# A mixture-of-experts decoder layer: small parameters loaded as rows and transposed on TensorE, x loaded first, expert weights loaded one expert a turn

**Profiler page.** One profiled execution on the slowest core, in us unless ns is written; L12 is line 12 of the kernel. 1 busy time (PEld: TensorE's weight loads), 2 busy tenths in 40 slices (PEclk: granted clock), 3 DMA queues, 4 the chain that ended last, 5 costly groups with the idle time before them and its releaser, 6 DMA issues. The chain is left out here.

```text
span 415.1 us, 13185 instructions
## 1 busy us (share of the span) xinstructions
PE 330.5 (80%) x3394; PEld 245.4 (59%) x3395; DVE 315.0 (76%) x1549; ACT 256.7 (62%) x747; POOL 155.8 (38%) x364
## 2 busy tenths in 40 slices
PE   1476894999999999999999989766149989988930
PEld 0353463675676666666566655444149889888830
DVE  1244873899999999999999997872637888888850
ACT  1133662677677777768767776542128888888830
POOL 8111210241442343244134223320322767676762
PEclk9998996999999999999999999985559999999975
DMA  4502395111212211111211111000121222121100
GB/s 71 120 13 51 72 335 76 46 49 40 51 46 52 51 38 53 38 45 45 48 44 42 25 33 32 23 4 12 52 73 30 56 58 58 53 55 51 46 19 0
DMA packets 39798, 21.90 MB, mean 53 GB/s; under 512 B 12732, under 2 KB 36543, under 8 KB 39760
## 3 DMA queue, kind: packets, MB, share of 16 engines
q1 hardware_dynamic: 36736, 16.85, 17.4%
q0 software_dynamic: 2304, 4.27, 3.2%
q10 hardware_dynamic: 720, 0.34, 0.3%
HBM read 12.37 MB, written 5.39 MB: 43 GB/s over the span
## 5 line engine op out<-in xcount | busy, mean ns | idle before, releaser
L727 DVE MAX8 top<-bank_s 128x8 f32<-128x64 f32 x512 | 69.9, 213 | 8.7 <-PE bank_s L987 8.6
L537 ACT ACTIVATE p_t<-bank_s 128x1024 f32<-128x1024 f32 x32 | 32.7, 1023 | 37.8 <-PE bank_s L1023 37.8
L662 ACT ACTIVATE h_t<-bank_s,b_t 128x128 f32<-128x128 f32 x160 | 43.5, 382 | 17.9 <-PE bank_s L1200 17.9
L460 POOL DMA_INDIRECT slots<-rows,slot x32 | 31.7, 991 | 56.4 <-DVE slot L837 51.5
L494 POOL DMA_INDIRECT out<-g_out,g_tok x40 | 39.7, 992 | 21.8 <-POOL g_tok L488 11.5
L445 POOL CAST parts<-top 128x16 bf16<-128x16 f32 x32 | 6.5, 202 | 104.6 <-DVE top L727 104.6
L1200 PE MATMUL bank_s<-g_ln_t,w_own 128*128 128x128 f32 x320 | 41.7, 285 | 0.7 <-DVE g_ln_t L950 0.4
L1200 PEld LDWEIGHTS bank_s<-g_ln_t,w_own 128*128 128x128 f32 x320 | 38.9, 199 | 2.8 <-issue 1.7
L733 DVE TENSOR_TENSOR out_of<-bank_s,top 128x1024 bf16<-128x1024 f32 x32 | 39.0, 1218 | 0.6
L987 PE MATMUL bank_s<-k_diag,qx_t 64*64 64x512 f32 x256 | 35.6, 626 | 3.7 <-DMA k_diag<-kx_t 3.4
L1023 PEld LDWEIGHTS bank_s<-ident,prob 128*128 128x128 f32 x256 | 28.4, 143 | 15.5 <-ACT prob L543 15.1
(11 more groups left out here) (186 smaller groups left out, 812.9 us busy)
## 6 DMA issues: line engine op xcount, KB each, us to landing
k_diag<-kx_t SPq DMA_DIRECT2D x128, 32.0 KB, 2.0
g_in<-slots SPq DMA_DIRECT2D x40, 66.0 KB, 1.8
x_in<-in_x SPq DMA_DIRECT2D x16, 128.0 KB, 2.2
c_in<-in_ctx SPq DMA_DIRECT2D x16, 128.0 KB, 2.1
w_sb<-in_L_ffn_w SPq DMA_DIRECT2D x1, 2048.0 KB, 9.5
out<-g_out,g_tok POOLq DMA_INDIRECT x40, 2.3
b_sb<-in_L_ffn_b SPq DMA_DIRECT2D x1, 512.0 KB, 5.1
slots<-rows,slot POOLq DMA_INDIRECT x32, 2.3
```

Of the source, the lines that this page charges most:

```text
L460: pool.indirect_dma_start(out=slots[:], out_offset=bass.IndirectOffsetOnAxis(ap=slot[:, u:u + 1], axis=0), in_=rows[:, u, :], in_offset=No ...
L537: act.activation(p_t[:, u].rearrange("p j q -> p (j q)"), bank_s[:, 2 * u:2 * u + 2, :].rearrange("p b n -> p (b n)"), ACT.Copy).then_inc( ...
L662: act.activation(h_t[:, u, P * k:P * k + P], bank_s[:, u, P * k:P * k + P], ACT.Relu, bias=b1_t[:, bass.ds(own[u] * FC + k, 1)]).then_inc( ...
L727: last = dve.max(top8[:, u, h, :], bank_s[:, 2 * u + h // (HEADS // 2), SEQ * (h % (HEADS // 2)):SEQ * (h % (HEADS // 2)) + SEQ])
```

**Starting point.**

| what | before |
|---|---|
| median of 3 runs | 416.96 us (415.85 to 417.61) |
| the profiled execution's own time; its span | 417.13 us; 415.1 us |
| busy: PE / DVE / ACT / POOL | 330.5 / 315.0 / 256.7 / 155.8 us |
| first stage, start of its first transposes of x | 15.77 us |
| PE and DVE busy, 0 to 15.8 us | 1.92 and 3.31 us |
| PE and DVE busy, 56 to 74 us (18 us) | 11.78 and 9.72 us |
| PE and DVE busy, 74 to 92 us (18 us) | 17.49 and 16.70 us |
| first `score` of a turn, starts in later turns | 88.19, 103.30, 117.81, 132.56 us |
| first load of all, `w_raw`, issue; median to landing | 0.78 us; 1.9 us |
| `x_in` load of 128 KB, `v_bias` load of 64 KB, issue to landing, in the first 16 us | 4.8 us, 2.7 us |
| one `k_diag` copy, issue to landing; eight of them issued in | 2.0 us; 5.2 us |
| w1 or w2 load of 2,048 KB, issue to landing | 9.5 us |

**Computes.**

```python
def attn(x, W_qkv, b_qkv, ln_w, ln_b):            # self, linear, band of 32
    q, k, v = jnp.split(x @ W_qkv + b_qkv, 3, axis=-1)
    scores = jnp.einsum('bid,bjd->bij', q, k) / np.sqrt(C * 32)
    out = jnp.einsum('bij,bjd->bid', scores * band_mask, v)
    return layer_norm(out, ln_w, ln_b)
def xattn(query, key, value, ...):                # 16 heads of 8, on the context
    q, k, v = heads(query @ Wq.T + bq), heads(key @ Wk.T + bk), heads(value @ Wv.T + bv)
    rel = jnp.einsum('bhqd,bhkd->bhqk', q, k) * scale
    threshold = jax.lax.top_k(rel, 6)[0][..., -1:]
    attn = jax.nn.softmax(jnp.where(rel < threshold, -jnp.inf, rel), axis=-1)
    return merged(jnp.einsum('bhqk,bhkd->bhqd', attn, v)) @ Wo.T + bo
def ffn(x, centroids, ln_g, ln_b, w1, b1, w2, b2):  # 8 experts, 128 -> 512 -> 128
    eid = jnp.argmax(x @ centroids.T, axis=-1)
    alpha = jax.nn.sigmoid(jnp.sum(x * centroids[eid], axis=-1, keepdims=True))
    xln = normalised(x) * ln_g[eid] + ln_b[eid]
    y = relu(xln @ w1[eid] + b1[eid]) @ w2[eid] + b2[eid]
    return x + alpha * y
x = layernorm(x + attn(x, ...))
x = layernorm(x + xattn(x, ctx, ctx, ...))
x = layernorm(x + ffn(x, ...))
```

**Modification.** x of the first pair is loaded first, then the weights of its projections. Biases, centroids and the experts' scale, shift and b1 are loaded as rows into one 61-row tile, partly on ScalarE's queue, transposed by one TensorE instruction and copied to `par_t`, of which the former tiles are now slices. GpSimd makes the constants of the first turns first and the others at its third turn. The waits of the prologue are gone: each constant or weight has a semaphore, waited for in the turn that first uses it. The transposes of the cross-attention weights, the `bo` product and the small VectorE preparations have moved into turns 0 to 4. SyncE's unrolled turns are 8 instead of 4, and the loads of w1, w2 and b2 are made one expert a turn, behind the `k_diag` copies, in the last 8 turns.

```diff
@@ -52,6 +52,10 @@
 BIG = 16384.0
 ROUNDS = EPAIRS // 2 + EXPERT_STAGES // 2
 E_BITS, R_BITS = 3, 9
+B1_AT = 3 * EXPERTS
+X_BIAS_AT = B1_AT + EXPERTS * FC
+QK_BIAS_AT = X_BIAS_AT + 3
+PARAMS = QK_BIAS_AT + 2
 LIST_STEPS = 16
...
-        g_t = sb("g_t", [P, EXPERTS])
...
+        b1_t = par_t[:, B1_AT:B1_AT + EXPERTS * FC]
+        x_bias = par_t[:, X_BIAS_AT:X_BIAS_AT + 3]
+        qk_bias = par_t[:, QK_BIAS_AT:QK_BIAS_AT + 2]
         w1_sb = sb("w1_sb", [P, EXPERTS, F])
         w2_sb = sb("w2_sb", [P, EXPERTS, FC * D])
-        b1_t = sb("b1_t", [P, EXPERTS * FC])
         b2_sb = sb("b2_sb", [P, EXPERTS, D])
...
@@ -255,6 +261,10 @@
             if not (isinstance(n, int) and n <= 0):
                 eng.wait_ge(what, n)
+        def nth(i, n):
+            return isinstance(i, int) and i == n
...
@@ -291,32 +301,15 @@
                 eng.dma_start(slots[bass.ds(row, P), :], pad_rows[:]).then_inc(padded, 16)
         KDIAG = 16 * (HEADS // 2)
-        SMALL = 16 * 13
+        PAR_IN = 16 * 8
+        LN_IN = 16 * 3
+        EXPERT_IN = 16 * 3 * EXPERTS
         block = es.enter_context(nc.Block())
         @block.sync
         def _(sp):
-            with nc.allow_non_contiguous_dma(reason="small weights by row"):
-                sp.dma_start(w_raw[:, 0, :], wq).then_inc(xw_in, 16)
-                sp.dma_start(w_raw[:, 1, :], wk).then_inc(xw_in, 16)
-                sp.dma_start(w_raw[:, 2, :], wv).then_inc(xw_in, 16)
-                sp.dma_start(w_raw[:, 3, :], wo).then_inc(xw_in, 16)
-                sp.dma_start(wqkv_sb[:], w_qkv).then_inc(small_in, 16)
-                sp.dma_start(qk_bias[:], b_qkv[0:2 * D].rearrange("(c p) -> p c", p=P)).then_inc(small_in, 16)
-                sp.dma_start(v_bias[:], b_qkv[2 * D:3 * D].unsqueeze(0).to_broadcast([P, D])).then_inc(small_in, 16)
-                sp.dma_start(ln_w_sb[:], ln_w.unsqueeze(0).to_broadcast([P, D])).then_inc(small_in, 16)
-                sp.dma_start(ln_b_sb[:], ln_b.unsqueeze(0).to_broadcast([P, D])).then_inc(small_in, 16)
-                for n, b in enumerate((bq, bk, bv)):
-                    sp.dma_start(x_bias[:, n:n + 1], b.unsqueeze(1)).then_inc(small_in, 16)
-                sp.dma_start(bo_sb[:], bo.unsqueeze(0).to_broadcast([P, D])).then_inc(small_in, 16)
-                sp.dma_start(cent_t[:], centroids.rearrange("e d -> d e")).then_inc(small_in, 16)
-                sp.dma_start(g_t[:], ffn_g.rearrange("e d -> d e")).then_inc(small_in, 16)
-                sp.dma_start(b_t[:], ffn_b.rearrange("e d -> d e")).then_inc(small_in, 16)
...
+                sp.dma_start(w1_sb[:, bass.ds(e, 1), :], w1[bass.ds(e, 1)].rearrange("e d f -> d e f")).then_inc(expert_in, 16)
+                sp.dma_start(w2_sb[:, bass.ds(e, 1), :].rearrange("p e (c d) -> p (e c) d", c=FC),
+                             w2[bass.ds(e, 1)].rearrange("e (c p) d -> p (e c) d", p=P)).then_inc(expert_in, 16)
+                sp.dma_start(b2_sb[:, bass.ds(e, 1), :].rearrange("p e d -> p (e d)"),
+                             b2[bass.ds(e, 1)].to_broadcast([P, D])).then_inc(expert_in, 16)
             def feed(i, on, odd):
                 if on[0]:
-                    load_x(i, odd)
+                    if not nth(i, 0):
+                        load_x(i, odd)
                     load_c(i, odd)
+                if nth(i, 0):
+                    for n, w in enumerate((wq, wk, wv, wo)):
+                        sp.dma_start(w_raw[:, n, :], w).then_inc(xw_in, 16)
+                    sp.dma_start(ln_w_sb[:], ln_w.unsqueeze(0).to_broadcast([P, D])).then_inc(ln_in, 16)
+                    sp.dma_start(ln_b_sb[:], ln_b.unsqueeze(0).to_broadcast([P, D])).then_inc(ln_in, 16)
+                    sp.dma_start(bo_sb[:], bo.unsqueeze(0).to_broadcast([P, D])).then_inc(ln_in, 16)
+                if nth(i, 2):
+                    sp.wait_ge(kd_zero, 1)
                 if on[2]:
                     after_alone(sp, (s_ps[1], i - 3),
@@ -340,17 +349,21 @@
                         sp.dma_start(k_diag[own, odd, :, at:at + 2 * SEQ],
                                      kx_t[own].rearrange("p s e k -> p s (e k)")).then_inc(kdiag_in, 16)
-            for i in range(4):
+            load_x(0, 0)
+            sp.dma_start(wqkv_sb[:], w_qkv).then_inc(wqkv_in, 16)
+            sp.dma_start(par_raw[QK_BIAS_AT:PARAMS, :], b_qkv[0:2 * D].rearrange("(c p) -> c p", p=P)).then_inc(par_in, 16)
+            sp.dma_start(par_raw[B1_AT:X_BIAS_AT, :], b1.rearrange("e (c p) -> (e c) p", p=P)).then_inc(par_in, 16)
+            sp.dma_start(par_raw[0:EXPERTS, :], centroids).then_inc(par_in, 16)
+            sp.dma_start(v_bias[:], b_qkv[2 * D:3 * D].unsqueeze(0).to_broadcast([P, D])).then_inc(wqkv_in, 16)
+            for i in range(PAIRS // 2):
                 feed(i, [k <= i for k in range(3)], i % 2)
-            sp.dma_start(w1_sb[:], w1.rearrange("e d f -> d e f")).then_inc(w1_in, 16)
-            sp.dma_start(w2_sb[:].rearrange("p e (c d) -> p e c d", c=FC),
-                         w2.rearrange("e (c p) d -> p e c d", p=P)).then_inc(w2_in, 16)
-            with nc.allow_non_contiguous_dma(reason="biases by row"):
-                sp.dma_start(b1_t[:], b1.rearrange("e (c p) -> p (e c)", p=P)).then_inc(b12_in, 16)
-            with sp.Fori(2, PAIRS // 2) as r:
+                if i == 4:
+                    sp.wait_ge(s_rank, 6)
+                    sp.dma_start(slots[EXPERTS * REGION:EXPERTS * REGION + P, :], pad_rows[:]).then_inc(padded, 16)
+            with sp.Fori(PAIRS // 4, PAIRS // 2) as r:
                 for odd in range(2):
                     feed(2 * r + odd, [True] * 3, odd)
+                    load_expert(2 * r + odd - PAIRS // 2)
             for i in range(PAIRS, PAIRS + 2):
                 feed(i, [i - k < PAIRS for k in range(3)], i % 2)
...
@@ -384,54 +397,55 @@
         @block.gpsimd
         def _(pool):
             pool.memset(ident[:], 0.0).then_inc(s_ident, 1)
+            pool.memset(idle[:], 0.0).then_inc(s_consts, 1)
+            scale = float(np.sqrt(D * SPAN).astype(np.float32))
+            pool.memset(band[:], 1.0 / scale).then_inc(s_band, 1)
...
-            pool.iota(row_no_i[:], pattern=[[0, 1]], base=0, channel_multiplier=1).then_inc(s_iota, 1)
-            pool.iota(steps_i[:], pattern=[[P, TOKENS // P]], base=0, channel_multiplier=0).then_inc(s_iota, 1)
-            pool.memset(v_diag[:], 0.0).then_inc(s_sel, 1)
-            pool.memset(pad_rows[:], 0.0).then_inc(s_sel, 1)
-            pool.memset(one8[:], 1.0).then_inc(s_sel, 1)
-            pool.wait_ge(s_sel, 12)
-            pool.memset(pad_rows[:, TOK:TOK + 1], NO_TOKEN).then_inc(s_sel, 1)
-            pool.wait_ge(small_in, SMALL)
-            pool.memset(idle[:], 0.0).then_inc(s_consts, 1)
...
+            pool.memset(k_diag[:].rearrange("p o s n -> p (o s n)"), 0.0).then_inc(kd_zero, 1)
+            def more_constants():
+                pool.memset(v_diag[:], 0.0).then_inc(vd_zero, 1)
...
+                pool.affine_select(out=ident_big[:], in_=ident_big[:], compare_op=ALU.not_equal, fill=-BIG, base=0,
+                                   pattern=[[-1, P]], channel_multiplier=1).then_inc(s_half, 1)
+                pool.memset(before[:], 1.0).then_inc(s_rank, 1)
+                pool.memset(ones[:], 1.0).then_inc(s_rank, 1)
+                pool.memset(pad_rows[:], 0.0).then_inc(s_rank, 1)
+                pool.memset(one8[:], 1.0).then_inc(s_rank, 1)
+                pool.wait_ge(s_rank, 4)
+                pool.affine_select(out=before[:], in_=before[:], compare_op=ALU.is_ge, fill=0.0, base=-1,
+                                   pattern=[[1, P]], channel_multiplier=-1).then_inc(s_rank, 1)
+                pool.iota(expert_no_i[:], pattern=[[1, EXPERTS]], base=0, channel_multiplier=0).then_inc(s_iota, 1)
+                pool.iota(region_no_i[:], pattern=[[REGION, EXPERTS]], base=0, channel_multiplier=0).then_inc(s_iota, 1)
...
+                pool.memset(pad_rows[:, TOK:TOK + 1], NO_TOKEN).then_inc(s_rank, 1)
...
+                if nth(i, 1):
+                    pool.wait_ge(ln_in, LN_IN)
+                if nth(i, 2):
+                    more_constants()
+                    pool.wait_ge(bo_done, 1)
+                if nth(i, 3):
+                    pool.wait_ge(s_half, 3)
                 if on[6]:
...
@@ -473,7 +494,6 @@
                 if on[3]:
                     split(1)
-            pool.wait_ge(bo_done, 1)
             pipeline(pool, turn, STAGES, PAIRS, STAGES + 1)
...
@@ -511,16 +531,12 @@
         @block.scalar
         def _(act):
+            act.dma_start(par_raw[EXPERTS:2 * EXPERTS, :], ffn_g).then_inc(par_in, 16)
+            act.dma_start(par_raw[2 * EXPERTS:3 * EXPERTS, :], ffn_b).then_inc(par_in, 16)
+            for n, b in enumerate((bq, bk, bv)):
+                act.dma_start(par_raw[X_BIAS_AT + n:X_BIAS_AT + n + 1, :], b.unsqueeze(0)).then_inc(par_in, 16)
             act.add_instruction(mybir.InstLoadActFuncSet(name=nc.get_next_instruction_name(), ins=[], outs=[],
```

(145 more changed lines are left out.)

41 lines of the change are left out of this document (21 added, 20 removed).

**Estimate beforehand.** The prediction took two places that leave every engine idle, the prologue and the b1_t load holding SyncE's queue: 9.4 + 7.3 - 0.5 = 16.2 us saved, giving 400.8 us, range 397 to 407 us.

**Outcome.** The edit saved 3.9% of the run time.

| | before | after |
|---|---|---|
| median | 417.07 us (415.85 to 417.61, 4 runs) | 400.62 us (399.08 to 402.50, 4 runs) |
| ratio to before | | 0.9614, 95% interval 0.9581 to 0.9647 |
| the profiled execution's own time; its span | 417.13 us; 415.1 us | 400.47 us; 398.7 us |
| busy PE / DVE / ACT / POOL | 330.5 / 315.0 / 256.7 / 155.8 us | 326.8 / 314.7 / 256.3 / 155.8 us |

The engines do nearly the same work, and 16.4 us of the span are gone. The 40ths of the profile page and its GB/s line show the two places: PE's first slice has gone from 1 to 4 tenths and its seventh from 4 to 9, and the 4 MB burst of slice 6 (335 GB/s before) has become small steps in slices 12 to 22.

What follows compares the result with a forecast made beforehand.

Steps and rivals of the forecast that it cites:

- The start: Prologue: projections can start when v_bias lands near 5.8 us; self-attention scores near 10.7 instead of 20.37 us, 9.7 us less.
- The small work moved into turns 1 to 4: Turns 1 to 4: the bo product and other small work mostly fall in waits there; 0.3 us taken off, leaving 9.4.
- The stall: Fifth to sixth turn: the b1_t load holds SyncE's queue 11.21 us, delaying x and k_diag copies; b1 as rows returns 7.3 us.
- The expert loads in the last eight turns: Last eight turns: 512 KB of expert weights a turn, an estimated 2.4 us of transfer each; 0.5 us lost for all eight.
- The rival of the forecast: Last eight turns: expert loads delay k_diag copies or x some 2.4 us beyond slack each, 19 us, about 420 us; slower 0.02.
- The rest of the first stage and the expert stage: After the two idle places: the expert stage stays as it is; the sum holds no term for it.

**Why the prediction was right in its total, and where one step was wrong.**

The change saved 16.4 us by two causes. The first self-attention scores start at 10.70 instead of 20.37 us because TensorE no longer waits for every load and constant of the prologue, because x is loaded first, and because the list of loads ahead is shorter. And a stall of 7.69 us between the fifth and the sixth turn is gone because 4 MB of expert weights are no longer put in the load queue all at once, with a load of 4-byte elements behind them. The forecast of 400.8 us stands against 400.62 us, but the terms did not each come out, and one of them had its cause wrong.

- **The start, forecast 9.7 us to the first self-attention scores: 9.67 us.** The forecast said that the first projections can start as soon as v_bias has landed, at 5.8 us; they started at 6.06 us. It spoke of the load waited for as the last of the small ones; it was b2's, of 512 KB, issued at 9.43 us and there at 14.59 us. With only the waits of the prologue put back, the scores started at 17.27 us, when the last load arrived at 11.46 us, and the kernel took 406.92 us. With only the order put back (the first x behind the small loads), x arrived at 11.00 us, the scores started at 16.69 us and the kernel took 406.77 us. So each of the two, put back alone, undoes 6.0 to 6.6 of the 9.67 us: the start is the latest of several arrivals, and both have to go. The other 3.1 to 3.7 us stay in both kernels. They go with what both kept: b2 out of the prologue, the biases as rows, five loads on ScalarE's queue. No run separates these. Issues are part of it: as the last of this list x was issued at 6.06 us, in the kernel before at 10.05 us.
- **The small work moved into turns 1 to 4, forecast as a loss of 0.3 us: a gain of 1.06 us came instead, and its cause stays open.** From the first self-attention scores to the first scores of the fifth turn the lead grew from 9.67 to 10.73 us. The four Q and K matmuls of the second turn took 2.08 us before and 1.13 us after, since TensorE had its full rate from about 9 us, where before it came only after 28 us. But in two other kernels that are the same as the changed one up to the fourth turn these matmuls took 2.07 us, and there the lead grew by 0.43 us and not at all; in two more they took 1.13 us, and it grew by 1.4 us. That looks like the clock; but with the prologue's waits or the old order put back they took 2.08 us, and the lead still grew by 1.5 and 1.0 us after the first scores. So this lead varies from trace to trace by as much as the gain itself, when the full rate comes varies with the same start, and the forecast loss of 0.3 us can be neither shown nor ruled out.

The window rows of the changed kernel show the granted clock. Columns are the stretch, its length, busy time of PE, PEld, DVE, ACT and POOL with their instructions, then the granted clock, DMA share and GB/s:

```profile
12.00:18.00 6.00, 3.46 (x20) 2.90 (x21) 4.06 (x18) 2.09 (x8) 4.11 (x17) 1.00 0.15 44
18.00:26.90 8.90, 4.80 (x41) 3.59 (x40) 5.45 (x22) 4.53 (x14) 2.49 (x4) 0.97 0.22 54
26.90:31.50 4.60, 4.42 (x16) 2.24 (x16) 2.47 (x18) 1.02 (x2) 0.14 (x1) 0.50 0.05 16
```

- **The stall, forecast 7.3 us: 7.69 us, but its cause was named wrongly.** The prediction took the 11.21 us issue of the transposed b1 load as that load's own cost. With this load put back alone, its issue took 0.59 us and the kernel 400.74 us, as the changed kernel does. What holds the queue is the two 2,048 KB loads ahead: in three kernels that had them, whatever was issued behind them was held for 10.70 to 11.00 us, be it b1 in elements, b2 in rows or x itself, while behind one expert's 512 KB the next issue took 0.35 us. With the two large loads whole and x behind them, the scores of the sixth turn came 2.1 us late against the changed kernel and the kernel took 402.04 us; with b2 between, 3.3 us and 404.20 us; with b1 in elements between, 7.0 us and 408.29 us. There the next load of x was itself held another 4.61 us behind b1's elements, which used up what slack was left. So 2.1 us of the stall are the large loads' alone, none are b1's alone, and about 5 us need both. Splitting the weights would have sufficed for this term, as the run with b1's elements put back shows; making rows of b1 alone would have left an estimated 2 us, those of the large loads. Whether it is the bytes of the two loads or w2's many rows of 512 bytes that fill the queue is not shown.
- **Not all of the stall was waiting.** Of the 7.69 us, 5.50 fall between the first scores of the fifth turn and the transposes of the next x; the other 2.19 us fall between these and the first scores of the sixth turn. After its 5.83 us of waiting TensorE was granted 0.51 of its clock (67.0 to 72.5 us), and the Q and K matmuls took 1.96 us, against 1.13 us at the same place in the changed kernel.

The Trainium skill, page "DMA: Bandwidth & Descriptors", section "Queues, rings and completion order", says that SyncE owns one ring on each of the 16 DMA engines and that each consumes its ring's descriptors in order. The traces are in keeping with it: with x right behind the weights, w2 landed at 51.9 us and x at 52.3 us. That the issue itself is then held is shown by the 10.76 us that x's issue took there.

- **The expert loads in the last eight turns, forecast as a loss of 0.5 us: no loss.** From the second scores of the ninth turn to those of the eighteenth the changed kernel took 132.35 us, and the one with the weights loaded whole, and nothing in those turns, 132.38 us. The rival of the forecast, a late key copy in every turn, did not occur.
- **The rest of the first stage and the expert stage, forecast as unchanged: 2.0 us lost.** The lead fell from 18.40 to 16.4 us: 0.44 us over these nine turns, 0.51 us to the last scores, 0.50 us to the first load of the expert stage, 0.55 us in the expert stage. Part of it is the profiled execution's own: its last scores took 1.76 us, those of the run with b1's elements alone put back 1.09 us, and from the last scores to the first load of the expert stage they took 33.20 and 32.56 us. The remainder is not explained; it lies within the 3.4 us by which the changed kernel's own executions differ.

So the total came out to 0.2 us by luck as well: 1.3 us more than forecast up to the fifth turn, which the forecast gives no reason for, and 0.4 us more on the stall met a loss of 2.0 us where 0.5 were allowed.

**What to carry to other kernels.**

A long issue in a load queue can belong to the loads ahead of it, as all of those here did: ask what is still in flight before blaming the form of the held one, and put large loads that nobody needs soon one small piece at a time behind the loads that each turn needs. At the start, list what the first instruction of the critical path truly needs, load that first and let every other load and constant be waited for where it is used; done without the other, either of the two leaves some 6 of the 9.7 us in place. Two costs in one queue can be worth far more together than the sum of each alone, since each alone may still fit in the slack. And before a gain of a microsecond early in a kernel is credited to an edit, compare several traces with the same start.

**What the runs showed of the hardware that was not expected.**

- Behind two loads of 2,048 KB the next issue on the same queue was held for 10.70, 10.76, 11.00 and, in the kernel before, 11.21 us, whatever it was. A load of 4,096 elements of 4 bytes alone was issued in 0.59 us, and the load behind it in 2.51 us; with the two large loads ahead as well, the load behind it took 4.56 and 4.61 us to issue.
- A load of 128 KB took 2.30 us from issue to use as the first of the kernel and 4.94 us as the thirteenth.
- When TensorE gets its full rate early in a kernel varies between executions with the same start: the same matmuls of the second turn took 1.13 us in three such traces and 2.07 us in two, though the work before them was the same. They took 2.08 us in the kernel before and in the run with the prologue's waits put back.
